# The 25th gathered row becomes sixteen 0/1 products, in a graph and slice-attention layer

## What was changed

GpSimd gathers ranks 1 to 24. For rank 25 the batch's table, 2 MB, is loaded once a batch into SBUF (partition p, place j holds row 16 p + j). TensorE spreads the keys of the 25th neighbour over the partitions, VectorE compares them with the row numbers, which makes sixteen 128x128 matrices of 0 and 1, and sixteen products with the table add up to the picked rows in PSUM. The floor and the picked row enter the maximum in one operation. The room on chip comes from hydra's tiles, which now share one (its convolution taps are loaded again in each batch). The order in each slot is changed: half of the search moves behind the second normalisation's statistics on VectorE; h_t goes ahead of the exponentials on ScalarE, and the mask and the next batch's normalisation go to the end of the slot; the bit packing on TensorE follows the logits and the picks. The last of the four mix products joins the other three.

```diff
+GATHERS = S - 1
...
-        gathered = sb("gathered", [P, 2, S * C])
-        agg = sb("agg", [P, C])
+        gathered = sb("gathered", [P, 2, GATHERS * C])
+        pick_table = sb("pick_table", [P, TILES, C])
+        pick_sel = sb("pick_sel", [P, TILES, P])
...
         # SyncE
+            def load_picks(table):
+                sp.dma_start(pick_table[:, :, :], table[0:N, :].rearrange("(p m) c -> p m c", m=TILES)
+                             ).then_inc(pick_landed, 16)
...
+                    if isinstance(i, int) and i == PAIRS - 1 and s == 1 and exists(n + 1):
+                        for slot in range(2):
+                            sp.wait_ge(table_stored[slot], 16 * (PAIRS * (b + 2) + 1))
+                        sp.wait_ge(picks_psum, n + 1)
+                        load_picks(tables[1 - own])
...
         # GpSimd
-                    for k in range(S):
+                    for k in range(GATHERS):
                         pool.indirect_dma_start(
...
         # VectorE
+            def select_rows(m):
+                v.wait_ge(key_spread, m + 1)
+                if not isinstance(m, int) or m > 0:
+                    v.wait_ge(picks_psum, m)
+                v.tensor_tensor(pick_sel[:, :, :], bank[7][:, 0:P].unsqueeze(1).to_broadcast([P, TILES, P]),
+                                pick_id[:, :].unsqueeze(2).to_broadcast([P, TILES, P]), ALU.is_equal
+                                ).then_inc(selected, 1)
...
-                    v.tensor_scalar(agg_f[:, :], agg[:, :], floor[:, s:s + 1], None, ALU.max).then_inc(agg_ready, 1)
+                    v.wait_ge(picks_psum, n + 1)
+                    v.scalar_tensor_tensor(out=agg_f[:, :], in0=agg_f[:, :], scalar=floor[:, s:s + 1],
+                                           in1=bank[4][:, C:2 * C], op0=ALU.max, op1=ALU.max).then_inc(agg_ready, 1)
...
                     if exists(n + 4):
-                        top32(by_segment, by_column)
+                        top32(HALVES[0], by_segment, by_column)
...
                     v.bn_aggr(mv2[:, :], stats2[:, :]).then_inc(ln2_var_ready, 1)
+                    if exists(n + 1):
+                        select_rows(n + 1)
+                    if exists(n + 4):
+                        top32(HALVES[1], by_segment, by_column)
...
         # ScalarE
+                    act.wait_ge(h_psum, n + 1)
+                    nc.scalar.activation(h_t[:, :, :], ...)
                     if mixing:
                         mix_steps(b, i, s, 0)
                     if exists(n - 1):
                         exponentials(n - 1)
-                    act.wait_ge(h_psum, n + 1)
-                    nc.scalar.activation(h_t[:, :, :], ...)
+                    if mixing:
+                        mix_steps(b, i, s, 1)
+                    act.wait_ge(ln2_var_ready, n + 1)
+                    normalise(xn2[:, s, :], x2[:, s, :], mv2, rstd2, xn2_ready)
+                    act.wait_ge(xn2t_psum, n + 1)
+                    nc.scalar.activation(xn2_t[:, :, :], ...)
+                    if exists(n - 1):
+                        keep_turned(n - 1, 1 - s, p - 1 + s)
                     if exists(n + 5):
                         make_mask(n + 5)
                     for slot, q in to_normalise(p, s, prepare):
                         normalise1(2 * q + slot, slot, q)
...
         # TensorE
+            def spread_keys(m, s):
+                pe.wait_ge(pick_keyed, m + 1)
+                mm(bank[7][:, 0:P], pick_key[:, s:s + 1].to_broadcast([P, P]), ident[:, :], start=True, stop=True
+                   ).then_inc(key_spread, 1)
+
+            def pick_rows(m, batch):
+                pe.wait_ge(pick_landed, 16 * (batch + 1))
+                pe.wait_ge(selected, m + 1)
+                for j in range(TILES):
+                    last = mm(bank[4][:, C:2 * C], pick_sel[:, j, :], pick_table[:, j, :], start=(j == 0),
+                              stop=(j == TILES - 1))
+                last.then_inc(picks_psum, 1)
...
                     mm(bank[4][:, 0:C], ones[64:65, :], wg_b, start=False, stop=True).then_inc(gnn_psum, 1)
-                    if finish:
-                        pe.wait_ge(out_ready, ending[-1][0] + 3)
-                    if exists(n + 5):
-                        pack_bits(n + 5)
+                    if exists(n + 1):
+                        pe.wait_ge(keys_ready, n + 5 if exists(n + 4) else TOTAL)
+                        if finish:
+                            pe.wait_ge(out_ready, ending[-1][0] + 3)
+                        spread_keys(n + 1, 1 - s)
...
                     mm(bank[5][:, :], ones[0:1, :], blog, start=False, stop=True).then_inc(logits_psum, 1)
+                    if exists(n + 1):
+                        pick_rows(n + 1, b + 1 if isinstance(i, int) and i == PAIRS - 1 and s == 1 else b)
+                    if finish:
+                        pe.wait_ge(out_ready, ending[-1][0] + 3)
+                    if exists(n + 5):
+                        pack_bits(n + 5)
```

More of the change, by code:

```diff
@@ L99, in adj_ffn @@
         w_dt = sb("w_dt", [P, 4, G])
-        conv_bc = sb("conv_bc", [G, CONV * K3])
+        shared = sb("shared", [P, CONV * K3])
+        conv_bc = shared[0:G, :]
+        tok_sum = shared[:, 0:2 * DI].rearrange("p (k c) -> p k c", k=2)
+        xbc, prod = shared[:, 0:CONV], shared[:, CONV:CONV + DI]
+        xs_t = shared[:, CONV + DI:CONV + DI + 4 * G].rearrange("p (m c) -> p m c", m=4)
+        bc_t = shared[0:G, CONV + DI + 4 * G:CONV + DI + 4 * G + 2 * P]
+        gram = shared[:, CONV + DI + 4 * G + 2 * P:CONV + DI + 5 * G + 2 * P]
         dt_b = sb("dt_b", [G, 1])
@@ L120, in adj_ffn @@
         floor = sb("floor", [P, 2])
-        gathered = sb("gathered", [P, 2, S * C])
-        agg = sb("agg", [P, C])
+        gathered = sb("gathered", [P, 2, GATHERS * C])
+        pick_table = sb("pick_table", [P, TILES, C])
+        pick_sel = sb("pick_sel", [P, TILES, P])
+        pick_id = sb("pick_id", [P, TILES])
+        pick_key = sb("pick_key", [P, 2])
         agg_f = sb("agg_f", [P, C])
@@ L147, in adj_ffn @@
         rstd1 = sb("rstd1", [P, 4])
-        tok_sum = sb("tok_sum", [P, 2, DI])
         snorm = sb("snorm", [P, 4])
@@ L155, in adj_ffn @@
         u_t = sb("u_t", [P, 4, G])
-        v3 = sb("v3", [G, K3, CONV])
+        v3 = conv_bc.rearrange("p (c k) -> p k c", k=K3)
         dt_y = sb("dt_y", [G, G])
@@ L163, in adj_ffn @@
         decay = sb("decay", [G, G])
-        xbc = sb("xbc", [P, CONV])
-        gram = sb("gram", [P, G])
         w_mix = sb("w_mix", [P, H, G])
@@ L168, in adj_ffn @@
         z_r = sb("z_r", [G, DI])
-        prod = sb("prod", [P, DI])
-        bc_t = sb("bc_t", [G, 2 * P])
-        xs_t = sb("xs_t", [P, 4, G])
         y1 = u
@@ L175, in adj_ffn @@
         yg_t = u_t
-        z_e, z_r, prod, bc_t, yg, ysq = (t[:, :] for t in (z_e, z_r, prod, bc_t, z_e, z_r))
+        z_e, z_r, yg, ysq = (t[:, :] for t in (z_e, z_r, z_e, z_r))
         ot_pair = sb("ot_pair", [P, 4, P])
@@ L207, in adj_ffn @@
         zero_rows_stored = sem("zero_rows_stored")
+        pick_landed = sem("pick_landed")
         rows_gathered = [sem(f"rows_gathered{s}") for s in range(2)]
@@ L225, in adj_ffn @@
         gather_free = sem("gather_free")
+        pick_keyed = sem("pick_keyed")
+        key_spread = sem("key_spread")
+        selected = sem("selected")
+        picks_psum = sem("picks_psum")
         gathers_begun = sem("gathers_begun")
@@ L262, in adj_ffn @@
         xs_copied = sem("xs_copied")
-        mix3_psum = sem("mix3_psum")
-        mix_half = sem("mix_half")
         v3_ready = sem("v3_ready")
+        taps_landed = sem("taps_landed")
         softplus_parts = sem("softplus_parts")
@@ L285, in adj_ffn @@
         mix_ready = sem("mix_ready")
-        N_WEIGHTS = 20
+        N_WEIGHTS = 19
         N_SLICE_LOADS = 7
@@ L402, in _ @@
                 (w_dt[:, :, 32:32 + H], in_w_t[:, DI + CONV + H:].rearrange(chunks, p=P)),
-                (conv_bc[:, :], conv_w.partition_broadcast(G)),
                 (convb, conv_b),
@@ L421, in _ @@
             sp.wait_ge(first_table_stored, 16 * TILES // CHUNK)
+            def load_picks(table):
+                sp.dma_start(pick_table[:, :, :], table[0:N, :].rearrange("(p m) c -> p m c", m=TILES)
+                             ).then_inc(pick_landed, 16)
+            load_picks(tables[0])
             def load_to_finish(m, s, loads):
@@ L521, in _ @@
                               allow_small_or_imprecise_dtypes=True))
+            stepped(pool.iota(pick_id[:, :], pattern=[[-1, TILES]], base=N, channel_multiplier=-TILES,
+                              allow_small_or_imprecise_dtypes=True))
             stepped(pool.iota(bit_index[:, :], pattern=[[1, SEG]], base=0, channel_multiplier=0,
@@ L580, in make_keys, with top32 @@
                 v.tensor_tensor(keys[:, :], keys[:, :], bank[7][:, C:2 * C], ALU.add).then_inc(keys_ready, 1)
-            def top32(*jobs):
-                for r in range(TOP // 8):
+            def top32(rounds, *jobs):
```

(96 more changed lines are left out.)

## What the kernel has to compute

```python
mask = A != 0
pri = -jnp.arange(N, dtype=jnp.float32)
scores = jnp.where(mask, pri, neg_inf)
vals, idx = jax.lax.top_k(scores, S)                 # S = 25, N = 2048
feats = jax.vmap(lambda x, i: x[i])(X, idx)          # X = layernorm(x)
feats = jnp.where((vals > neg_inf)[..., None], feats, neg_inf)
agg = feats.max(axis=2)
agg = jnp.where((degree <= S)[..., None], jnp.maximum(agg, 0.0), agg)
out = jax.nn.relu(jnp.einsum('bnf,fo->bno', jnp.concatenate([X, agg], -1), W) + b)
...
x = x + gnn(adj, layernorm(x))
x = x + slice_attention(layernorm(x))
```

## Where the time went without the edit

| | before |
|---|---|
| time, median of 3 | 4211.85 us |
| profiled execution, its own time / its span | 4216.93 us / 4215.1 us |
| TensorE matmul busy | 2585.8 us (61%) |
| VectorE busy | 2956.0 us (70%) |
| ScalarE busy | 1840.6 us (44%) |
| GpSimd busy | 3067.3 us (73%) |
| mean granted TensorE clock | 0.709 |
| HBM read / written | 660.53 / 83.89 MB |
| first and last gather begin at | 31.9 / 4061.3 us |

### Profiler output for the unedited kernel

The page is one execution under the profiler, slowest core; times in us unless marked ns, Lnnn a source line. Parts: engine busy times, 40 slices in busy tenths (PEclk is TensorE's granted clock), DMA queues, the critical chain, the costliest instruction groups (busy, mean ns, idle before and its releaser), DMA issues.

```text
span 4215.1 us, 39511 instructions
## 1 busy us (share of the span) xinstructions
PE 2585.8 (61%) x7632; PEld 1443.0 (34%) x7632; DVE 2956.0 (70%) x5410; ACT 1840.6 (44%) x5388; POOL 3067.3 (73%) x3252
## 2 busy tenths in 40 slices
PE   2454446665667656675566666666656666566667
PEld 1222223333334333343233333343333433334335
DVE  6666668766678667777677677777667877678642
ACT  3454544444444444454444454444534445334220
POOL 6777777777777777777777777777777777777740
PEclk7666667666677777677776766777667776767777
DMA  7555555555556565555555555555655555555541
GB/s 236 176 163 177 165 164 173 161 177 192 174 176 194 183 198 177 175 188 192 175 190 182 175 184 193 176 184 190 200 174 177 175 190 186 186 163 174 181 128 69
DMA packets 342597, 747.15 MB, mean 177 GB/s; under 512 B 73179, under 2 KB 189407, under 8 KB 325984
## 3 DMA queue, kind: packets, MB, share of 16 engines
q0 software_dynamic: 153600, 419.64, 33.2%
q1 hardware_dynamic: 170336, 291.51, 19.8%
q10 hardware_dynamic: 18432, 33.56, 2.1%
HBM read 660.53 MB, written 83.89 MB: 177 GB/s over the span
## 4 chain that ended last, share of the span: by engine, by line
POOL 35%; issue 14%; PE 13%; DVE 12%; ACT 10%; DMA 7%; DVEq 5%; ACTq 2%; SPq 2%; POOLq 0%
POOL sb_gathered L564 35%; DVE sb_agg L737 8%; DMA sb_sw_cur<-turned_weights 4%; ACT sb_mask L958 4%; DVEq L739 4%; ACT sb_expo L967 3%; PE bank L1119 2%; DMA sb_gathered<-normed_table,sb_indices 2%; PE bank L1263 1%; ACT sb_mask L961 1%; ACTq L938 1%; PE bank L1129 1%; ACTq L960 1%; PE bank L1190 1%; PE bank L1247 1%
## 5 line engine op out<-in xcount | busy, mean ns | idle before, releaser
L564 POOL DMA_INDIRECT sb_gathered<-normed_table,sb_indices x3200 | 3055.4, 955 | 993.9 <-issue 989.1
L737 DVE TENSOR_REDUCE sb_agg<-sb_gathered 128x256 f32<-128x6400 f32 x128 | 1401.7, 10950 | 6.7 <-DMA sb_gathered<-normed_table,sb_indices 6.7
L967 ACT ACTIVATE sb_expo<-bank,sb_head_neg 128x64 f32<-128x64 f32 x1024 | 305.4, 324 | 1502.4 <-DVE sb_head_neg L713 1502.1
L1190 PE MATMUL bank<-sb_gnn_w,sb_h_t 128*128 128x256 f32 x1024 | 464.8, 633 | 523.5 <-ACT sb_h_t L1005 523.5
L1190 PEld LDWEIGHTS bank<-sb_gnn_w,sb_h_t 128*128 128x128 f32 x1024 | 315.2, 323 | 632.6 <-ACT sb_h_t L1005 566.5
L958 ACT ACTIVATE sb_mask<-sb_adj_t 128x2048 bf16<-128x2048 int32 x128 | 509.3, 3979 | 35.8 <-DMA sb_adj_t<-in_adj 35.8
L1119 PE MATMUL bank<-sb_mix,sb_sw_cur 128*128 128x256 f32 x896 | 322.3, 523 | 49.3 <-DMA sb_sw_cur<-turned_weights 25.8
L1210 PE MATMUL bank<-sb_wlog,sb_xn_t 128*128 128x512 f32 x512 | 308.8, 734 | 60.6 <-ACT sb_xn_t L1018 60.6
L1129 PE MATMUL bank<-sb_mask,sb_pack 128*128 128x256 bf16 x1024 | 196.8, 357 | 221.7 <-ACT sb_mask L961 199.9
L1139 PE MATMUL bank<-sb_sw,sb_xn 128*128 128x512 f32 x512 | 322.8, 765 | 0.0
L1185 PE MATMUL bank<-sb_ident,sb_agg_f 128*128 128x128 f32 x256 | 72.6, 378 | 365.3 <-DVE sb_agg_f L740 365.3
(11 more groups left out here) (205 smaller groups left out, 3814.0 us busy)
## 6 DMA issues: line engine op xcount, KB each, us to landing
sb_adj_t<-in_adj SPq DMA_DIRECT2D x128, 1024.0 KB, 7.4
sb_gathered<-normed_table,sb_indices POOLq DMA_INDIRECT x3200
turned_weights<-sb_swt_out ACTq DMA_DIRECT2D x128, 256.0 KB, 4.6
sb_sw_cur<-turned_weights SPq DMA_DIRECT2D x112, 256.0 KB
sb_x_t<-in_x SPq DMA_DIRECT2D x128, 128.0 KB
sb_xn_t<-normed_table SPq DMA_DIRECT2D x128, 128.0 KB, 7.8
x_rows<-sb_x SPq DMA_DIRECT2D x128, 128.0 KB, 2.7
sb_ln_x<-in_x SPq DMA_DIRECT2D x112, 128.0 KB
```

Of the source, the lines that this page charges most:

```text
L564: pool.indirect_dma_start(out=gathered[:, s, k * C:(k + 1) * C], out_offset=None, in_=tables[own], in_offset=bass.IndirectOffsetOnAxis(ap= ...
L737: v.tensor_reduce(agg[:, :], gathered[:, s, :].rearrange("p (k c) -> p c k", k=S), AX_X, ALU.max).then_inc(gather_free, 1)
L967: last = nc.scalar.activation(expo[:, cols], bank[5][:, cols], ACT.Exp, bias=head_neg[:, h:h + 1], accum_out=head_sum[:, h:h + 1])
L1190: mm(bank[4][:, 0:C], h_t[:, k, :], wg[:, k, :], start=(k == 0), stop=False)
```

## Measured

The edit cost 9.4% of the run time.

The changed kernel takes 4603.8 us (median of 4 runs, 4598.86 to 4622.79) against 4212.76 us before: a ratio of 1.0937, interval 1.0905 to 1.0969, so about 391 us slower.

What follows compares the result with a forecast made beforehand. The prediction took GpSimd's gathers as the bound in the steady part: 4212 us, less 162 us for the dropped gathers, plus 27 us for overruns, gave 4077 us, between 4045 and 4190.

Steps and rivals of the forecast that it cites:

- GpSimd bounds, a gather less saves 162 us.: GpSimd's row gathers: one of 25 dropped in each of 128 slots, at 1.265 us each, saves 162 us.
- 30.4 foreseen: GpSimd's time for one slot after the change, about 30.4 us, if it stays the bound.
- h_t and the weights' turn, moved ahead, give the chain room; off goes a sixth of the gain for overruns.: Slot chain: earlier h_t and weights' turn expected to give room; about a sixth of the gain, 27 us, deducted for overruns.
- Two buffers leave GpSimd about 18 us of slack.: Slots with hydra work: one buffer's reduction takes 11 us during 30 us of gathers into the other, leaving about 18 us.
- The picks, 8 to 14 us at the two clock levels.: TensorE: sixteen products, 32 records, add 8 to 14 us to 20.2 us a slot, at higher or lower clock.
- 2.5 foreseen: VectorE's added comparison of 2048 elements per partition, about 2.5 us, against 0.4 us saved in the reduction.
- The denser work: TensorE: denser work expected to be granted the higher clock level more often; mean granted clock before was 0.709.
- The way to the other side: TensorE, clock staying at 0.71: 34 us a slot, becomes the bound, ends near 4500 us; slower overall had chance 0.17.

## Review

### Why the prediction was wrong

The main cause of the 391 us is the place of one piece of work in one engine's order: ScalarE's normalisation of the next batch's rows went to the very end of its slot, and SyncE, which must store these rows before its program comes to the next slot's loads, issued the loads late. That closes a loop from slot to slot: TensorE waits for these loads before it can turn the maximum, ScalarE waits for that turn to copy it (h_t, the first piece of its slot), and the late normalisation comes at the end of the same slot of ScalarE. The load of the slot's rows went out 24.5 us after h_t on the mean, 11.9 us in the kernel before. With that normalisation alone moved right behind the exponentials, and all the rest of the change kept, the kernel took 4064.5 us instead of 4603.8; with it left at the end but its store moved from SyncE's queue to ScalarE's, 4060.5 us.

- **"GpSimd bounds, a gather less saves 162 us."** Right as a mechanism, and nearly in size, once the loop is broken: 4212.4 - 4064.5 = 148 us with the normalisation moved ahead, where GpSimd's time other than issue and work is 14 us and a slot of the fifth batch takes 30.2 us for the 30.4 foreseen. In the changed kernel GpSimd wasn't the bound any more: 546 us of its idle time were waits.
- **"h_t and the weights' turn, moved ahead, give the chain room; off goes a sixth of the gain for overruns."** This step failed: it took the new order for a gain to the chain and put overruns at 27 us. The prediction followed what the new order brings forward and not what it pushes back, nor which other engine waits for the piece pushed back. It priced only GpSimd, VectorE and TensorE, and SyncE, which only issues transfers, not at all. The loop is 37.4 us in the slot that was looked at, against 30.4 us of gathers. The new order with 25 gathers and without any of the picking work took 4599 us. Whether moving h_t and the weights' turn ahead gains anything by itself was not run.
- **"Two buffers leave GpSimd about 18 us of slack."** Slack can take up a slot that overruns now and then. Here the mean overran: by the starts of h_t the fifth batch took 589 us for 16 slots, 36.8 us each, and GpSimd waited up to 21.6 us for a reduction.
- **The picks, 8 to 14 us at the two clock levels.** They took 7.2 us of TensorE in a slot on the mean, and 7.17 us in one at a granted clock of 1.00; the comparison took 2.29 us for the 2.5 foreseen. The denser work did get the higher level more often, as was expected: a mean of 0.822, and 0.868 with the normalisation moved ahead, against 0.709 before.
- **The way to the other side, "the clock stays at 0.71, TensorE becomes the bound, near 4500 us".** The time came out 104 us above it, but for another reason, so that nearness is luck. The clock rose, TensorE was busy for 71% of the span and waited for loads; with one product in place of sixteen the kernel still took 4634.6 us.

The Trainium skill, "Perfetto Trace Analysis", section "Optimization Strategy", tells its reader to look for the gaps on the engine that should be busy, find what each waits for, and make that dependency start sooner. The traces agree: in the changed kernel the gap ahead of the gathers led to the reduction, then to TensorE, to its load, to SyncE, and to ScalarE, and starting that piece sooner gave back 539 us.

### What to carry to other kernels

When a change reorders an engine's program, follow the work that moves later as carefully as the work that moves earlier, through every in-order queue that waits for it; a queue that only issues transfers counts as an engine, and what stands behind its wait is late too. The length of such a wait tells little: SyncE waited 1435.9 us at the store of the normalised rows in the faster kernel before and 1495.8 us in the changed one, each from 1500 to 3500 us; when in the slot the wait ends decides. A store that waits for the end of a slot should not stand ahead of the loads that start the next slot in the same queue. Before new work is blamed, run the new order without it: here that one kernel, at 4599 us, showed the whole loss.

### What was not expected of the hardware

The kernel with less work on TensorE was slower: with one product in place of sixteen it took 4634.6 us (4632.0 to 4637.2) instead of 4603.8 (4598.9 to 4622.8), at a mean granted clock of 0.691 instead of 0.822, and the records of the product that finishes an old tile, which lies in the loop, took 622 ns instead of 564. In the kernel with the normalisation moved ahead, where TensorE was busy for 78% of the span, the clock was 0.868 and the same records took 410 ns. The three pages have these rows, in this order:

```profile
L1161 PE MATMUL bank<-sb_mix,sb_sw_cur 128*128 128x256 f32 x896 | 398.8, 622 | 57.5 <-DMA sb_sw_cur<-turned_weights 29.1
...
L1161 PE MATMUL bank<-sb_mix,sb_sw_cur 128*128 128x256 f32 x896 | 354.0, 564 | 48.6 <-DMA sb_sw_cur<-turned_weights 37.9
...
L1161 PE MATMUL bank<-sb_mix,sb_sw_cur 128*128 128x256 f32 x896 | 236.4, 410 | 67.1 <-DMA sb_sw_cur<-turned_weights 59.3
```

That the clock alone costs the 31 us is not shown. The Trainium skill, "TensorE: Matmul & The Clock Gate", section "What's actually happening", says that the slow clock is the default and that activity releases it; the mean clocks of these three kernels, higher where TensorE was busier (57%, 71% and 78% of the span), agree.
